# The routing path's gating product as two GpSimd instructions, its tanh first in ScalarE's step

## The chip, the cores and the metric

One core of one Trainium2 chip runs the whole program in one launch. The metric is device time in microseconds. The kernel before took 1074.8 us in the median of 3 runs (1069.62 to 1075.97).

## The reference, cut to what matters

Four sequences of 512 tokens with 512 features go through two layers. Layer 0 mixes the side input along time (a bidirectional weighted average, called `ratio` here), scales it by a sigmoid of `x`, and sends it through a feed-forward network with quantised activations and ternary weights; the result is added to `x`. Layer 1 mixes the same side input with its own decay, scales it by a sigmoid of the new `x`, and sends each token to 4 of 32 experts.

```
mix0 = sigmoid(x) * (num0 / den0) * tf          # layer 0, before its network
h    = silu(bit_linear(mix0, w_gate)) * bit_linear(mix0, w_up)
x    = x + bit_linear(rms_norm(h), w_down)
mix1 = sigmoid(x) * (num1 / den1) * tf          # layer 1: the gating product of the change
logits = mix1 @ gate_w.T                        # top 4 of 32, then the experts
```

The sigmoid is computed as 1 + tanh(x/2); the factor of a half is in the ratio already. So a gating product is (tanh + 1) times a column of `ratio`.

## The kernel before, in words

Three stages follow each other. `setup` and `mix` build the two ratios, `S["ratio"][0]` for layer 0 and `S["ratio"][1]` for layer 1, each 128 partitions by 16 columns of 512. `bitnet_route`, the fused stage, runs layer 0's network and layer 1's routing over 16 tiles of 128 tokens. `experts` then gathers the routed rows.

The fused stage is a software pipeline of 20 steps, written out by hand. `Parts(i)` says which parts a step i has: the network's four chunks of tile i (`mid`, steps 0 to 15), the quantised input of tile i+1 (`front`), the second half of the network for tile i-1 (`back`, steps 1 to 16), the gating and logits of tile i-2 (`route_front`, steps 2 to 17), the choice of experts of tile i-3 (`route_back`, steps 3 to 18) and the scatter of token numbers into the lists of tile i-4 (`scatter`, from step 4). Each engine has a `step` function that issues its instructions in a fixed order; engines meet only at semaphores. The helper `done(n)` is n+4, since each counter starts at 4.

The order in a full step, with the profile's lines:

- VectorE: affine of the scores (L1058), `hidden` chunk 0 (L1040), `max` (L1062), layer 0's gating product of tile i+1 (`front_mix`, L1010), indices (L1066), `b_quant` of tile i-1 (L1124), chunk 1, **the gating product of tile i-2** (`gate`, L1030), one-hot (L1074), the maximum of tile i+1 and its scalars (L1016 to L1021), `choose` (L1079), chunk 2, `count` (L1086), `f_quant` (L1026), chunk maxima (L1045) with chunk 3 and the ranks between them, `places` (L1100, L1102), the step's scalars (L1159 to L1167), the residual sum into x of tile i-1 (L1170), `place` (L1108). The last chunk maximum needs the fourth product of GpSimd. Chunk 3 needs the second `square` of ScalarE.
- ScalarE: tanh of tile i+1 (L855), silu of chunk 0 (L890), the rounding of `hidden_ln` of tile i-1 (t2, L910), silu 1, **the tanh of tile i-2** (`mixed_tanh`, L872), `square` 0 (L896), silu 2, copy of the transposed `b_quant` (L901), copy of the transposed mixed rows (L877), rounding of tile i+1 (L859), silu 3, the second copy L901, `square` 1 and 2, a copy (L865), the scores (L882, L883), `square` 3.
- GpSimd: token numbers (L967), two scatters (indirect DMAs, L973) that wait for `place`, the product of `hidden` and the norm's weights for chunk 0 (L960), a scatter, the product for chunk 1, a scatter, the products for chunks 2 and 3, a power (L990).
- TensorE: chunks 0 to 2 (gate L787, up L792), transposes of `b_quant` (L817), transposes of the mixed rows of tile i-2 (L761, which wait for `mixed`), chunk 3, ranks (L779, L780), first half of `down` (L799), transposes of tile i+1 (L754), logits (L769), second half of `down`.
- SP: stores x of tile i when L1170 has made it (L733), then the mixed rows of the same tile when `mixed` says so (L735).

The two tanh share one buffer, `rth = th`. So L855 waits for the last gating product, and L872 for layer 0's product L1010.

Of the kernel before, what the change touches and what calls it, by code (L numbers as in the profile page):

```python
# [24 lines left out]
ALU = mybir.AluOpType  # L25
ACT = mybir.ActivationFunctionType
# [5 lines left out]
TILES = TOKENS // P  # L32
# [23 lines left out]
def done(n):  # L56
    return n + LEAD
# [510 lines left out]
def bitnet_route(nc, A, S):  # L568


    with ExitStack() as ctx:
# [3 lines left out]
        def sem(name):  # L575
            return ctx.enter_context(nc.semaphore(name))
# [4 lines left out]
        th = sb("f_tanh", [P, C], F32)  # L581
# [26 lines left out]
        gated = sem("b_front_gated")  # L608
        scaled = sem("b_scaled")
        to_done = sem("b_front_rounded")  # L610
        q_done = sem("b_front_quant")
# [5 lines left out]
        h_done = sem("b_hidden")  # L617
        sq_done = sem("b_squares")
        hp_done = sem("b_hidden_ln")
        var_done = sem("b_var")  # L620
        r_done = sem("b_rsqrt")
# [6 lines left out]
        x_done = sem("b_x")  # L628
# [4 lines left out]
        assert RANK == E * JT  # L633
        rth = th
        oT = sb("r_mixed_T", [P, CT, P], F32)
# [35 lines left out]
        rtanh = sem("r_tanh_done")  # L671
        mixed = sem("r_mixed_done")
        turned = sem("r_turned")
        oT_done = sem("r_T_done")
# [43 lines left out]
        def col(ap, i):  # L718
            return ap[:, i, :]
# [127 lines left out]
        def _(act):  # L847
# [3 lines left out]
            def front_tanh(i, par):  # L851
                act.wait_ge(x_first if i < 2 else x_rest, 16)
                act.wait_ge(scaled, done(i))
                act.wait_ge(mixed, done(i - FRONT_LAG - 1))
                nc.scalar.activation(th[:], col(S["x"], i), ACT.Tanh, scale=0.5).then_inc(tanh, 1)  # L855
# [11 lines left out]
            def mixed_tanh(r):  # L867
                act.wait_ge(x_done, done(r + 1))
                if r + FRONT_LAG + 1 < TILES:
                    act.wait_ge(gated, done(r + FRONT_LAG + 2))  # L870
                act.wait_ge(mixed, done(r))
                nc.scalar.activation(rth[:], col(S["x"], r), ACT.Tanh, scale=0.5).then_inc(rtanh, 1)  # L872

# [11 lines left out]
            def step(i, par, ii, on):  # L885
# [18 lines left out]
                if on.front:  # L904
                    front_tanh(i + 1, 1 - par)
                if on.mid:
                    chunk(0)
# [4 lines left out]
                if on.mid:  # L912
                    chunk(1)
                if on.route_front:
                    mixed_tanh(i - FRONT_LAG)
                if on.mid:
# [30 lines left out]
        def _(pool):  # L947
            for s in (hp_done, r_done, named):
                pool.sem_inc(s, LEAD)
            nc.gpsimd.iota(S["list"][:], pattern=[[0, E * JT + 1]], base=TOKENS, channel_multiplier=1).then_inc(blank, 1)  # L950
            pool.wait_ge(zeroed, 16)

            def step(i, par, ii, on):
# [22 lines left out]
                if on.scatter:  # L976
                    name_tokens()
                    scatter(0)
                    scatter(1)
                hidden(0)  # L980
                if on.scatter:
                    scatter(2)
# [12 lines left out]
        def _(dve):  # L995
            v = nc.vector
            for s in (gated, scaled, q_done, h_done, bs_done, q2_done, x_done, mixed, routed, placed):
                dve.sem_inc(s, LEAD)
# [24 lines left out]
            def front_quant(i, par):  # L1023
                dve.wait_ge(to_done, done(i + 1))
                dve.wait_ge(q_turned, done(i - 1))
                nc.vector.tensor_scalar(q[:, par, :], col(S["ratio"][0], i), -ROUND, QP, ALU.add, ALU.min).then_inc(q_done, 1)  # L1026

            def gate(r):
                dve.wait_ge(rtanh, done(r + 1))
                v.scalar_tensor_tensor(out=col(S["ratio"][1], r), in0=rth[:], scalar=1.0, in1=col(S["ratio"][1], r),  # L1030
                                       op0=ALU.add, op1=ALU.mult).then_inc(mixed, 1)

            def step(i, par, ii, on):
# [93 lines left out]
                if on.mid:  # L1127
                    chunk(1)
                if on.route_front:
                    gate(i - FRONT_LAG)  # L1130
                if on.route_back:
# [599 lines left out]
```

## Time and profile before

The profiled execution took 1076.7 us; its span, from the first to the last instruction, is 1075.0 us.

| engine | busy us | share of the span | instructions |
|---|---|---|---|
| TensorE (PE) | 920.7 | 86% | 6016 |
| VectorE (DVE) | 766.5 | 71% | 1597 |
| ScalarE (ACT) | 684.4 | 64% | 1196 |
| GpSimd (POOL) | 629.7 | 59% | 660 |

These shares are means over three stages with different limits. The fused stage goes from about 238 to 507 us. What a change in it is worth is read from its own rows: which wait ends last there. An engine's busy time can contain waiting, where an instruction has started and is held up inside.

### The profile page before, as it was taken

The numbers are of one execution on the slowest core, as the hardware profiler recorded it, in microseconds if no ns is written. First come the engines' busy times: TensorE is split into PE (matmuls) and PEld (weight loads), VectorE is DVE, ScalarE is ACT, GpSimd is POOL, SyncE is SP. The second block draws the span as 40 slices with busy tenths as digits, with TensorE's granted clock in tenths as the row PEclk, the third lists the DMA queues.
The fourth block names the chain that finished last, engine by engine and source line by source line (L and its number), as shares of the span: only waits on it lengthen the run. The fifth ranks groups of instructions, "written<-read, shape, count | busy, mean of one in ns | idle before, by whom it ended". The sixth has DMA issues, their size and how long they took to land.

```text
span 1075.0 us, 27163 instructions
## 1 busy us (share of the span) xinstructions
PE 920.7 (86%) x6016; PEld 770.8 (72%) x6017; DVE 766.5 (71%) x1597; ACT 684.4 (64%) x1196; POOL 629.7 (59%) x660
## 2 busy tenths in 40 slices
PE   4998688847899999973399999999899998899994
PEld 4998687833455555542389989898899987898883
DVE  6999699936999999985463664737467567556761
ACT  3988688976888888861554554736356456455741
POOL 3689799853467787774435545554455444455343
PEclk9999899978999999986699999999999999999998
DMA  6445443113101011111995695767768869878543
GB/s 198 158 162 175 140 138 121 59 47 131 40 30 41 30 41 41 40 40 38 285 285 97 139 246 120 191 146 170 198 136 217 207 147 256 204 159 212 122 80 49
DMA packets 107492, 143.51 MB, mean 133 GB/s; under 512 B 14848, under 2 KB 64896, under 8 KB 107296
## 3 DMA queue, kind: packets, MB, share of 16 engines
q1 hardware_dynamic: 87248, 98.88, 29.4%
q0 software_dynamic: 20176, 43.84, 20.8%
q8 instruction: 29, 0.48, 0.2%
q14 instruction: 39, 0.32, 0.1%
HBM read 112.22 MB, written 30.46 MB: 133 GB/s over the span
## 4 chain that ended last, share of the span: by engine, by line
PE 23%; DMA 12%; issue 6%; POOLq 2%; DVEq 2%; POOL 2%; DVE 1%; SPq 1%; ACTq 1%; ACT 1%
DMA out<-s_x,e_target 7%; DMA s_x<-rows,e_index 3%; PE ps_e_gate L1488 2%; PE ps_e_gate L1489 2%; PE ps_e_gate L1490 2%; PE ps_e_up L1488 2%; PE ps_e_up L1489 2%; PE ps_e_up L1490 2%; PE ps_rows_T L1479 2%; POOLq L1312 2%; DMA e_stage_gate_up<-in_L_ffn_Wu 2%; PE ps_e_out L1490 2%; PE ps_e_out L1489 2%; PE ps_e_out L1488 2%; PE ps_hidden_T L1515 1%
## 5 line engine op out<-in xcount | busy, mean ns | idle before, releaser
L1440 POOL DMA_INDIRECT out<-s_x,e_target x80 | 131.5, 1644 | 178.5 <-issue 113.1
L1424 POOL DMA_INDIRECT s_x<-rows,e_index x81 | 92.6, 1144 | 74.9 <-POOL e_index L1421 70.9
L1488 PE MATMUL ps_e_gate<-e_gate_up_high,e_rows_T_high 128*128 x320 | 115.5, 361 | 0.0
L1587 ACT ACTIVATE s_x<-ps_e_out 128x512 f32<-128x512 f32 (+1 forms) x80 | 47.3, 592 | 95.2 <-PE ps_e_out L1493 91.4
L973 POOL DMA_INDIRECT lists<-token_of,place x64 | 78.2, 1222 | 49.9 <-DVE place L1108 34.3
L960 POOL TENSOR_TENSOR hidden_ln<-hidden,s_ln 128x512 f32<-128x512 f32 x64 | 83.6, 1316 | 39.0 <-DVE hidden L1040 23.2
L1489 PE MATMUL ps_e_gate<-e_gate_up_low,e_rows_T_high 128*128 x320 | 101.3, 317 | 0.0
L1488 PE MATMUL ps_e_up<-e_gate_up_high,e_rows_T_high 128*128 x320 | 99.5, 311 | 1.9 <-DVE e_gate_up_low L1606 1.7
L1490 PE MATMUL ps_e_gate<-e_gate_up_high,e_rows_T_low 128*128 x320 | 101.0, 316 | 0.0
L1490 PE MATMUL ps_e_up<-e_gate_up_high,e_rows_T_low 128*128 x320 | 98.8, 309 | 0.0
L1489 PE MATMUL ps_e_up<-e_gate_up_low,e_rows_T_high 128*128 x320 | 98.8, 309 | 0.0
L1606 DVE TENSOR_TENSOR e_gate_up_low<-e_stage_gate_up,e_gate_up_high (+1 forms) x64 | 61.3, 958 | 50.5 <-ACT e_gate_up_high L1553 32.2
L1553 ACT ACTIVATE e_gate_up_high<-e_stage_gate_up (+1 forms) x64 | 54.2, 846 | 67.2 <-SPq L1391 32.3
L1479 PE MATMUL ps_rows_T<-s_ident,s_x 128*128 128x128 f32 x324 | 51.5, 283 | 43.5 <-DMA s_x<-rows,e_index 33.4
L1617 DVE COPY e_row_weight<-s_x 128x1 f32 x81 | 12.3, 151 | 101.6 <-issue 94.3
L1479 PEld LDWEIGHTS ps_rows_T<-s_ident,s_x 128*128 128x128 f32 x324 | 39.2, 143 | 61.7 <-issue 25.4
L332 PE MATMUL ps_den<-s_ident,forward 128*128 128x128 f32 x256 | 53.8, 293 | 34.1 <-ACT den_over_floor L374 17.2
L787 PE MATMUL ps_gate<-s_wT,f_quant_T 128*128 128x512 bf16 x256 | 67.3, 386 | 2.3 <-ACT f_quant_T L865 2.3
L332 PEld LDWEIGHTS ps_den<-s_ident,forward 128*128 128x128 f32 x256 | 40.5, 200 | 38.1 <-issue 28.6
L792 PE MATMUL ps_up<-s_wT,f_quant_T 128*128 128x512 bf16 x256 | 66.6, 383 | 0.0
L1488 PE MATMUL ps_e_out<-e_down_high,e_hidden_T_high 128*128 x160 | 63.1, 394 | 1.0 <-ACT s_x L1587 1.0
L1490 PE MATMUL ps_e_out<-e_down_high,e_hidden_T_low 128*128 x160 | 63.8, 399 | 0.0
(217 smaller groups left out, 3108.7 us busy)
## 6 DMA issues: line engine op xcount, KB each, us to landing
e_stage_gate_up<-in_L_ffn_Wg SPq DMA_DIRECT2D x32, 384.0 KB, 5.8
e_stage_gate_up<-in_L_ffn_Wu SPq DMA_DIRECT2D x32, 384.0 KB, 6.7
s_x<-in_gate_T SPq DMA_DIRECT2D x16, 512.0 KB, 5.2
s_x<-in_up_T SPq DMA_DIRECT2D x16, 512.0 KB, 5.3
s_x<-in_down_T SPq DMA_DIRECT2D x16, 512.0 KB, 4.8
e_stage_down<-in_L_ffn_Wd SPq DMA_DIRECT2D x32, 256.0 KB, 4.0
e_stage_down<-in_L_ffn_Wd SPq DMA_DIRECT2D x64, 128.0 KB, 5.1
key<-in_side_T SPq DMA_DIRECT2D x16, 256.0 KB, 5.5
```

Of the source, the lines that this page charges most:

```text
L332: nc.tensor.matmul(out[:, here], fwd[q][l][:, here], S["ident"][:], start=True, stop=False)
L787: last = nc.tensor.matmul(ps_gate[n % 2][:], qT[:, par, k, :], S["wT"][0][:, k, n * 512:(n + 1) * 512], start=(k == 0), stop=(k == CT - 1))
L792: last = nc.tensor.matmul(ps_up[n % 2][:], qT[:, par, k, :], S["wT"][1][:, k, n * 512:(n + 1) * 512], start=(k == 0), stop=(k == CT - 1))
L960: nc.gpsimd.tensor_tensor(hp[:, par, n * 512:(n + 1) * 512], h[:, n % 2, :], S["ln"][:, n * 512:(n + 1) * 512], ALU.mult).then_inc(hp_done, 1)
L973: nc.gpsimd.indirect_dma_start(S["lists"], bass.IndirectOffsetOnAxis(place[par][:, k:k + 1], 0), token[par][:], None, bounds_check=P * 512 ...
L1424: nc.gpsimd.indirect_dma_start(x[:, n, :], None, S["rows"], bass.IndirectOffsetOnAxis(idx[:, n:n + 1], 0), bounds_check=TOKENS + P - 1).th ...
L1440: nc.gpsimd.indirect_dma_start(S["out"], bass.IndirectOffsetOnAxis(to[:, n:n + 1], 0), y[:, n, :], None, bounds_check=TOKENS + P - 1, oob_ ...
L1479: last = nc.tensor.transpose(ps_x[:, k * P:(k + 1) * P], x[:, n % XS, k * P:(k + 1) * P], S["ident"][:])
L1488: nc.tensor.matmul(out, lhs_hi[:, at], rhs_hi(k), start=(k == 0), stop=False)
L1489: nc.tensor.matmul(out, lhs_hi[:, at], rhs_lo(k), start=False, stop=False)
L1490: last = nc.tensor.matmul(out, lhs_lo[:, at], rhs_hi(k), start=False, stop=(k == parts - 1 and stacked is None))
L1606: last = nc.vector.tensor_tensor(lo, src, hi.bitcast(F32), ALU.subtract)
```

## The change

The gating product leaves VectorE. GpSimd computes it in two instructions, tanh + 1 in place and then the product, after its first `hidden` product and before its third scatter; a new semaphore, `raised`, stands between the two. The tanh writes into the column of `S["ratio"][0]` of the same tile, which layer 0 has used up by then, and not into the shared buffer. So the waits that guarded the buffer go. On ScalarE the tanh moves from behind the second silu to the place behind L855, ahead of the first silu; it waits only for its x.

```diff
             def front_tanh(i, par):
                 ...
-                act.wait_ge(mixed, done(i - FRONT_LAG - 1))
                 nc.scalar.activation(th[:], col(S["x"], i), ACT.Tanh, scale=0.5).then_inc(tanh, 1)
...
             def mixed_tanh(r):
                 act.wait_ge(x_done, done(r + 1))
-                if r + FRONT_LAG + 1 < TILES:
-                    act.wait_ge(gated, done(r + FRONT_LAG + 2))
-                act.wait_ge(mixed, done(r))
-                nc.scalar.activation(rth[:], col(S["x"], r), ACT.Tanh, scale=0.5).then_inc(rtanh, 1)
+                nc.scalar.activation(col(S["ratio"][0], r), col(S["x"], r), ACT.Tanh, scale=0.5).then_inc(rtanh, 1)
...
                 if on.front:
                     front_tanh(i + 1, 1 - par)
+                if on.route_front:
+                    mixed_tanh(i - FRONT_LAG)
                 if on.mid:
                     chunk(0)
...
                 if on.mid:
                     chunk(1)
-                if on.route_front:
-                    mixed_tanh(i - FRONT_LAG)
...
+            def gate(r):
+                pool.wait_ge(rtanh, done(r + 1))
+                nc.gpsimd.tensor_scalar(col(S["ratio"][0], r), col(S["ratio"][0], r), 1.0, None, ALU.add).then_inc(raised, 1)
+                pool.wait_ge(raised, r + 1)
+                nc.gpsimd.tensor_tensor(col(S["ratio"][1], r), col(S["ratio"][0], r), col(S["ratio"][1], r), ALU.mult).then_inc(mixed, 1)
...
                 hidden(0)
+                if on.route_front:
+                    gate(i - FRONT_LAG)
                 if on.scatter:
                     scatter(2)
...
-            def gate(r):
-                dve.wait_ge(rtanh, done(r + 1))
-                v.scalar_tensor_tensor(out=col(S["ratio"][1], r), in0=rth[:], scalar=1.0, in1=col(S["ratio"][1], r),
-                                       op0=ALU.add, op1=ALU.mult).then_inc(mixed, 1)
...
-                if on.route_front:
-                    gate(i - FRONT_LAG)
                 if on.route_back:
                     one_hot()
```

## Rows read from the trace of the kernel before

**Rows 1.** Busy time by stretches: length, PE, PEld, DVE, ACT, POOL, granted clock, DMA.
```profile
160.00:180.00 20.00, 15.81 (x137) 15.32 (x136) 19.50 (x24) 14.32 (x22) 19.50 (x17) 1.00 0.40 136
...
347.00:375.00 28.00, 26.20 (x165) 14.53 (x164) 27.44 (x76) 23.13 (x45) 21.77 (x20) 1.00 0.11 39
```

**Rows 2.** Order of time, GpSimd, one step: start, duration, engine, line, [idle before].
```profile
362.08 2.01 POOL L973 DMA_INDIRECT lists<-token_of,place  x1 [2.39 <-DVE place L1108]
364.39 0.98 POOL L973 DMA_INDIRECT lists<-token_of,place  x1 [0.30 <-issue]
365.41 1.27 POOL L960 TENSOR_TENSOR hidden_ln<-hidden,s_ln 128x512 f32<-128x512 f32 x1
366.84 1.02 POOL L973 DMA_INDIRECT lists<-token_of,place  x1 [0.17 <-issue]
367.89 1.28 POOL L960 TENSOR_TENSOR hidden_ln<-hidden,s_ln 128x512 f32<-128x512 f32 x1
369.34 1.10 POOL L973 DMA_INDIRECT lists<-token_of,place  x1 [0.17 <-issue]
370.47 2.50 POOL L960 TENSOR_TENSOR hidden_ln<-hidden,s_ln 128x512 f32<-128x512 f32 x2
```

**Rows 3.** Order of time, VectorE, the same step.
```profile
360.41 0.74 DVE L1170 SCALAR_TENSOR_TENSOR s_x<-ps_down,b_scalars,s_x 128x512 f32<-128x512 f32 x1
361.07 0.15 DVE L1108 SCALAR_TENSOR_TENSOR place<-rank_high,place_f 128x4 uint32<-128x4 int32 x1
...
362.75 1.21 DVE L1124 TENSOR_SCALAR b_quant<-hidden_ln 128x2048 bf16<-128x2048 f32 x1
...
364.61 0.68 DVE L1030 SCALAR_TENSOR_TENSOR s_ratio<-f_tanh,s_ratio 128x512 f32<-128x512 f32 x1
...
370.09 0.73 DVE L1040 SCALAR_TENSOR_TENSOR hidden<-ps_up,f_scalars,silu 128x512 f32<-128x512 f32 x1
...
372.39 0.61 DVE L1100 SCALAR_TENSOR_TENSOR place_f<-expert,rank 128x4 f32<-128x4 f32 x1
...
373.24 0.68 DVE L1045 TENSOR_REDUCE chunk_max<-hidden_ln 128x1 f32<-128x512 f32 x1
...
374.84 0.74 DVE L1170 SCALAR_TENSOR_TENSOR s_x<-ps_down,b_scalars,s_x 128x512 f32<-128x512 f32 x1
```

**Rows 4.** One line's instructions: duration in ns, minimum/median/maximum, first and last start.
```profile
L1086 DVE SCALAR_TENSOR_TENSOR before<-chosen,before x16: 181/1403/1419, 296.2 to 496.0; 128x32 f32<-128x32 f32 x16
```

**Rows 5.** Order of time, ScalarE, the same step and the next step's first silu.
```profile
360.53 2.09 ACT L910 ACTIVATE hidden_ln<-hidden_ln,s_round,b_scalars 128x2048 f32<-128x2048 f32 x1 [0.74 <-DVE b_scalars L1167]
362.53 0.67 ACT L890 ACTIVATE silu<-ps_gate,f_scalars 128x512 f32<-128x512 f32 x1
363.10 0.62 ACT L872 ACTIVATE f_tanh<-s_x 128x512 f32<-128x512 f32 x1
...
366.03 0.60 ACT L877 ACTIVATE r_mixed_T<-ps_down 128x512 f32<-128x512 f32 x1 [0.22 <-PE ps_down L761]
366.93 0.82 ACT L859 ACTIVATE s_ratio<-s_ratio,s_round,f_scalars 128x512 f32<-128x512 f32 x1 [0.30 <-DVE f_scalars L1021]
...
369.12 0.62 ACT L896 ACTIVATE square_junk<-hidden 128x512 bf16<-128x512 f32 x1
...
373.53 0.69 ACT L890 ACTIVATE silu<-ps_gate,f_scalars 128x512 f32<-128x512 f32 x1 [1.09 <-PE ps_gate L787]
```

**Rows 6.** Order of time, TensorE, the same step.
```profile
365.34 0.66 PE L761 MATMUL ps_down<-s_ident,s_ratio 128*128 128x128 f32 x4 [0.26 <-DVE s_ratio L1030]
```

**Rows 7.** Order of time, VectorE, in step 3, which has no scatters.
```profile
289.11 2.13 DVE L1124 TENSOR_SCALAR b_quant<-hidden_ln 128x2048 bf16<-128x2048 f32 x1
```

**Rows 8.** Order of time, GpSimd, beside the row above.
```profile
288.48 1.68 POOL L960 TENSOR_TENSOR hidden_ln<-hidden,s_ln 128x512 f32<-128x512 f32 x1 [2.55 <-DVE hidden L1040]
```

**Rows 9.** Groups by line, GpSimd: count, busy us, mean ns, idle before.
```profile
L474 POOL TENSOR_SCALAR s_x<-s_x 128x1024 f32<-128x1024 f32 x24 | 25.1, 1044 | 2.1
```

**Rows 10.** Order of time, GpSimd, in step 17.
```profile
490.29 0.97 POOL L973 DMA_INDIRECT lists<-token_of,place  x1 [0.30 <-issue]
```

More of the change, by code:

```diff
@@ L633, in bitnet_route @@
         assert RANK == E * JT
-        rth = th
         oT = sb("r_mixed_T", [P, CT, P], F32)
@@ L672, in bitnet_route @@
         mixed = sem("r_mixed_done")
+        raised = sem("r_tanh_raised")
         turned = sem("r_turned")
@@ L947, in _ @@
         def _(pool):
-            for s in (hp_done, r_done, named):
+            for s in (hp_done, r_done, named, mixed):
                 pool.sem_inc(s, LEAD)
@@ L996, in _ @@
             v = nc.vector
-            for s in (gated, scaled, q_done, h_done, bs_done, q2_done, x_done, mixed, routed, placed):
+            for s in (gated, scaled, q_done, h_done, bs_done, q2_done, x_done, routed, placed):
                 dve.sem_inc(s, LEAD)
```

## The prediction

> **What bounds the kernel now.** I read the page first, then the stage that the change touches by stretches, then one step of it engine by engine in order of time. In the stretch from 347 to 375 us [rows 1] VectorE is busy 27.44 of 28.00 us, TensorE 26.20, ScalarE 23.13 and GpSimd only 21.77. By that table VectorE sets the pace and GpSimd has room. The order of time says otherwise, and the reader is to see why.
>
> Call X the start of the residual sum (L1170), at 360.41; it returns at 374.84, so a step is 14.43 us [rows 3]. Follow what ends last. `place` (L1108) runs 361.07 to 361.22. The first scatter is GpSimd's next work and starts at 362.08, X+1.67. From there to the end of the fourth `hidden` product, 370.47+2.50 = 372.97, GpSimd waits for no other engine: its gaps are 0.30 or 0.17 of issue [rows 2]. The last `chunk_max` follows at 373.24, 0.27 later, and X returns 1.60 after that [rows 3]. In sum 0.81 + 0.86 + 10.89 + 0.27 + 1.60 = 14.43: the whole step. GpSimd's only real wait, 2.39 for `place` [rows 2], is part of this ring and no spare room. VectorE's 98% is partly waiting inside instructions: `count` (L1086) takes 181 ns at its shortest and 1403 in the median [rows 4], and L1100, a product over four columns, takes 0.61 us and ends with GpSimd's last product [rows 2, 3]. The product that the change removes (364.61 to 365.29) lies beside the ring.
>
> **What is removed.** Sixteen VectorE products of 0.68 us [rows 3], 10.9 us in all. I credit nothing: what comes behind on VectorE waits for GpSimd's products in any case, so L1086 and its neighbours wait longer by what is saved. The waits that go from the two tanh on ScalarE had cost nothing that rows show: before the old tanh at 363.10 there is no idle time [rows 5].
>
> **What the tanh does where it goes.** It has to wait for x of tile i-2, which is L1170 of the step before; that ends at X+0.74. In ScalarE's queue the first silu of the step and the rounding of `hidden_ln` (t2, L910) now stand behind that wait. Before, this silu ended 0.62 before X (373.53+0.69 = 374.22 against 374.84) and t2 began at X+0.12 [rows 3, 5]. A successor on ScalarE starts 0.1 before the end of the one ahead of it (362.53 against 362.62 [rows 5]). So the tanh begins at X+0.77, the silu at 0.77+0.52 = 1.29, t2 at 1.29+0.57 = 1.86, and t2 ends at 1.86+2.09 = 3.95. `b_quant` (L1124), which starts at X+2.34 now [rows 3], can't start before X+3.98. Late next: the transposes of `b_quant` on TensorE, and VectorE's second chunk.
>
> **What GpSimd gets.** Two instructions between the first product and the third scatter. The product has the operands and shape of `hidden` (L960), 1.27 us [rows 2]. The addition isn't in this stage; the nearest row is an instruction of the same kind with two operations (minimum, maximum) over 1024 columns, 1044 ns [rows 9]. Half of it, 0.52, is the floor and 1.04 the ceiling; I take 0.6, near the floor, since the columns are half. With 0.1 for the wait between the two, the pair costs 1.97 (1.9 to 2.4).
>
> Their place in time, from X: the first scatter starts at 1.67. It took 2.01 us because L1124 ran beside it: it ended at 364.09, 0.13 after L1124, while the later scatters take 0.98 to 1.10 [rows 2, 3]. L1124 is now late enough to miss it, so it ends at 2.65, the second scatter at 2.65+0.30+0.98 = 3.93, and the first `hidden` product is ready to start at 3.97. That is the moment at which L1124 is ready. The two don't run side by side: at 289.11 L1124 met a GpSimd product that ran from 288.48 to 290.16, and took 2.13 us in place of 1.21 [rows 3, 7, 8]. So the three GpSimd instructions and L1124 stand one behind another: 3.97 + 1.27 + 1.21 + 1.97 = 8.42. This is G, the end of the gating product; now it is 365.29, X+4.88 [rows 3]. If L1124 costs them nothing, G is 7.21.
>
> The Trainium skill (SBUF — State Buffer, Who interferes with whom) says that VectorE and GpSimd share one port pair under an exclusive lock, for a two-port form or one with two SBUF inputs, and that whoever issues first keeps it for the whole instruction. By that rule the saving on the scatter is paid back on `hidden` and G is the larger of the two values; the 2.13 us agree.
>
> **From G to the next X**, two ways. GpSimd: the old first product ended at 366.68 and X came 8.16 later [rows 2, 3], which gives 8.42+8.16 = 16.58. TensorE and ScalarE: the transposes of the mixed rows start 0.05 after the product [rows 3, 6], the copy 0.69 later, the second `square` 3.09 after the copy, less the 0.30 of waiting in front of L859, is 2.79 [rows 5, 6]; with 0.72 for that square and its accumulator read (0.62 in the row and an estimated 0.1) and 0.03 the last chunk of VectorE starts at G+4.28. From that chunk to X is 374.84-370.09 = 4.75, less 0.46 for L1100's wait: 4.29 [rows 3]. X comes back at 8.42+8.57 = 17.0. Today this second way has 9.55-8.57, about 1 us, of slack; G moves by 3.5, so it gets a wait. In TensorE's queue the fourth chunk, both halves of `down` and the logits stand behind that wait. I take 16.9, **+2.45 us a step**. From below: G at 7.21 gives 7.21+8.5 = 15.7, +1.3. From above: if L1124 also pushes VectorE's one-hot and maximum behind GpSimd's pair, the rounding L859 starts some 0.5 later, 17.4, +3.0.
>
> **Sum.** Steps 4 to 15 have chunks, gate and scatters: 12 x 2.45 = 29.4 (15.6 to 36). Steps 2 and 3 have a gate and no scatters; between nothing and 2.45 each, half: 2.5. In step 16 t2 waits for the tanh but for no silu: from X+0.12 to X+1.29, 1.2, and the gate still ends after the transposes: 1.5. In step 17 GpSimd's scatters follow each other with 0.30 of issue [rows 10] until the stage's lists are done, so the pair's 2.0 is added whole. Together 35.4. The stores of `rows` on SP start later by the same, hidden by the ten us until SP's next tile. The profiled execution took 1076.7 us (span 1075.0 and 1.7 around it), 0.2% over the median 1074.8; on the profile's own time this is 1112, on the median **1110 us**.
>
> **Rivals.** *VectorE is the bound* (faster, chance 0.05): if its 98% were all work, each step would lose 0.68, 16 x 0.68 = 10.9, and the time is 1064 to 1067. For it: rows 1. Against it: rows 2 and 4. It decides if `place` follows without GpSimd's last product ahead of it, that is if GpSimd ends a step over 2 us before the last `chunk_max`. The Trainium skill (Perfetto Trace Analysis, Optimizing Scalar/DVE Operations) says that with VectorE saturated, moving work even to GpSimd may pay, and warns of the shared port in the same place; the waits in rows 4 bear out the warning.
>
> *L1124 costs GpSimd nothing* (0.15): it starts just ahead of `hidden` beside the second scatter, and G is 7.21. Then 12 x 1.3 + 4.5 = 20, 1095 us.
>
> *The gate hides* (0.07): the ring closes elsewhere, and the 1.03 that the first scatter saves, with VectorE's 0.59 between starts, pay for most of 1.97; 0.35 a step, 4 to 6 us, 1080. Against it: nothing of VectorE's saving lies in the ring.
>
> *TensorE's clock falls* (0.03): TensorE now idles under 1 us in a step and would idle an estimated 4 of 17 (in front of the transposes of `b_quant`, in front of those of the mixed rows, and at the end). At 1.2 GHz what lies between the transposes and the last `down`, some 7 us, doubles, 12 x 7 = 84 more, 1194. Against it: from 160 to 180 us it was busy 15.81 of 20 with the granted clock at 1.00 [rows 1].
>
> **Numbers.** The forecast has 0.70, its own range 1097 to 1122. For 8 in 10 the range goes down to the second rival and up to the upper bound of the step with tail: 1088 to 1126. Within 1% (about what a measurement here can tell from no change) takes the hidden gate and part of the first rival: faster 0.04, same 0.08, slower 0.88.
>
> **What would show it.** Steps of 16 to 17.4 us between starts of L1170; t2 at about X+1.9; L1124 at X+4 or later, next to a GpSimd product; the first scatter near 1.0; TensorE idle in front of the mixed transposes with GpSimd as releaser. It is wrong if the steps stay under 14.8, or if GpSimd shows waits for `hidden` on VectorE between its products.

## The result and the profile after

The changed kernel takes 1162.2 us in the median of six runs (1160.5 to 1165.8), the kernel before 1074.5 us beside it (six runs, 1069.6 to 1076.3). The ratio is 1.082, with a 95% interval of 1.079 to 1.085. It is slower, as forecast, but by 88 us and not by 35; the forecast was 1110 us, its range 1088 to 1126. The profiled execution took 1160.5 us, its span 1158.8, so 83.8 more span than before.

All of it lies in the fused stage. In what follows X is again the start of the residual sum, which is L1167 in the changed kernel; the stage has sixteen of them, X1 to X16.

| stretch | before, us | after, us | more | forecast |
|---|---|---|---|---|
| X1 to X3 (2 steps, no scatters) | 29.63 | 37.81 | 8.2 | 2.5 |
| X3 to X15 (12 steps) | 173.10 | 245.65 | 72.6 | 29.4 |
| X15 to X16 | 11.58 | 15.23 | 3.7 | 3.5 with what follows |

Together that is 84.4 us. What lies ahead of X1 took 1.4 us less than before, and what follows X16 took 0.9 more; the forecast's 3.5 stands against 3.7 and that 0.9.

A full step takes 20.49 us where it took 14.43, and 16.9 were forecast. One of them, from 371.13 to 391.62, engine by engine. First ScalarE and VectorE of the kernel after in order of time (start, duration, engine, line, tile, and in brackets the idle time before and who ended it):

```profile
371.90 0.63 ACT L868 ACTIVATE s_ratio<-s_x 128x512 f32<-128x512 f32 x1 [2.15 <-DVE s_x L1167]
372.44 0.67 ACT L886 ACTIVATE silu<-ps_gate,f_scalars 128x512 f32<-128x512 f32 x1
373.01 2.08 ACT L908 ACTIVATE hidden_ln<-hidden_ln,s_round,b_scalars 128x2048 f32<-128x2048 f32 x1
...
383.44 0.69 ACT L886 ACTIVATE silu<-ps_gate,f_scalars 128x512 f32<-128x512 f32 x1 [0.41 <-PE ps_gate L787]
```

```profile
371.13 0.74 DVE L1167 SCALAR_TENSOR_TENSOR s_x<-ps_down,b_scalars,s_x 128x512 f32<-128x512 f32 x1
...
375.12 2.70 DVE L1123 TENSOR_SCALAR b_quant<-hidden_ln 128x2048 bf16<-128x2048 f32 x1 [0.37 <-ACT hidden_ln L908]
...
385.85 0.75 DVE L1039 SCALAR_TENSOR_TENSOR hidden<-ps_up,f_scalars,silu 128x512 f32<-128x512 f32 x1 [1.77 <-POOL hidden_ln L962]
...
389.76 0.16 DVE L1156 TENSOR_REDUCE b_scalars<-square_sums 128x1 f32<-128x4 f32 x1 [1.44 <-ACT square_junk L892]
...
391.62 0.74 DVE L1167 SCALAR_TENSOR_TENSOR s_x<-ps_down,b_scalars,s_x 128x512 f32<-128x512 f32 x1
```

The tanh stands where it was forecast: it starts at X+0.77, t2 (L908) at X+1.88 instead of X+0.12 [rows 5], `b_quant` (L1123) at X+3.99 instead of X+2.34 [rows 3]. `b_quant` takes 2.70 us instead of 1.21. GpSimd of the same step shows beside what:

```profile
372.80 1.08 POOL L975 DMA_INDIRECT lists<-token_of,place  x1 [2.40 <-DVE place L1107]
374.19 1.25 POOL L975 DMA_INDIRECT lists<-token_of,place  x1 [0.30 <-DVE hidden L1039]
375.46 1.27 POOL L962 TENSOR_TENSOR hidden_ln<-hidden,s_ln 128x512 f32<-128x512 f32 x1
376.69 2.48 POOL L951 TENSOR_SCALAR s_ratio<-s_ratio 128x512 f32<-128x512 f32 x1
379.26 1.26 POOL L953 TENSOR_TENSOR s_ratio<-s_ratio 128x512 f32<-128x512 f32 x1
```

The first scatter is short (1.08, where it took 2.01 [rows 2]), since `b_quant` no longer runs beside it. `b_quant` waits until the `hidden` product ends at 376.73 and runs until 377.82; the new addition (L951) starts at 376.69, is held until that moment, and needs 1.35 more. The gating product L953 ends at 380.52, X+9.39. What this does to TensorE is what the forecast had put at nothing:

```profile
374.19 1.03 PE L792 MATMUL ps_up<-s_wT,f_quant_T 128*128 128x512 bf16 x4
377.88 1.07 PE L817 MATMUL ps_back_T<-s_identb,b_quant 128*128 128x128 bf16 x16 [2.67 <-DVE b_quant L1123]
380.58 1.11 PE L761 MATMUL ps_down<-s_ident,s_ratio 128*128 128x128 f32 x4 [1.63 <-POOL s_ratio L953]
381.49 1.91 PE L787 MATMUL ps_gate<-s_wT,f_quant_T 128*128 128x512 bf16 x4
383.19 1.91 PE L792 MATMUL ps_up<-s_wT,f_quant_T 128*128 128x512 bf16 x4
...
385.61 2.10 PE L799 MATMUL ps_down<-s_wT,b_quant_T 128*128 128x512 bf16 x8
...
388.63 1.89 PE L799 MATMUL ps_down<-s_wT,b_quant_T 128*128 128x512 bf16 x8
```

TensorE waits 2.67 us for `b_quant`, works for about a microsecond and waits 1.63 us for the gating product. Before the first wait four products of a chunk take 1.03 us, behind the second 1.91. The transposes between the two waits still take 1.07, as they do in the trace of the kernel before. The 1.91 is the lower of its two levels, 1.2 instead of 2.4 GHz; the windows of the kernel after (length, busy time of each engine, granted clock, DMA) say the same:

```profile
160.00:180.00 20.00, 17.24 (x138) 16.92 (x137) 19.93 (x24) 15.10 (x22) 19.51 (x18) 0.91 0.41 136
...
347.00:375.00 28.00, 23.70 (x124) 12.48 (x123) 20.03 (x57) 17.28 (x32) 16.67 (x16) 0.88 0.08 29
...
420.00:480.00 60.00, 47.47 (x236) 25.48 (x236) 45.18 (x112) 36.16 (x66) 40.78 (x37) 0.83 0.08 27
```

From 347 to 375 us the clock was 1.00 before [rows 1] and is 0.88 now; from 420 to 480 it was 0.97 and is 0.83.

### The profile page after: what moved, and what is told of

The parts are those of the page before. It is cut to its first block and busy times, and to the rows that moved or that the text cites. A ratio compares the mean times of both kernels' runs of the same rounds, so it can differ in the third digit from the quotient of the medians.

```text
span 1158.8 us, 27163 instructions
## 1 busy us (share of the span) xinstructions
PE 958.4 (83%) x6016; PEld 789.0 (68%) x6017; DVE 779.7 (67%) x1581; ACT 686.8 (59%) x1196; POOL 678.1 (59%) x692
## 5 line engine op out<-in xcount | busy, mean ns | idle before, releaser
L975 POOL DMA_INDIRECT lists<-token_of,place x64 | 70.1, 1096 | 50.7 <-DVE place L1107 36.4
L787 PE MATMUL ps_gate<-s_wT,f_quant_T 128*128 128x512 bf16 x256 | 79.7, 442 | 3.4 <-ACT f_quant_T L864 2.3
L1039 DVE SCALAR_TENSOR_TENSOR hidden<-ps_up,f_scalars,silu 128x512 f32<-128x512 f32 x64 | 47.8, 747 | 51.6 <-POOL hidden_ln L962 19.4
L332 PE MATMUL ps_den<-s_ident,forward 128*128 128x128 f32 x256 | 54.0, 294 | 32.3 <-DVE backward L519 16.9
L792 PE MATMUL ps_up<-s_wT,f_quant_T 128*128 128x512 bf16 x256 | 78.8, 438 | 0.0
L799 PE MATMUL ps_down<-s_wT,b_quant_T 128*128 128x512 bf16 x256 | 64.6, 397 | 0.0
```

Of the source, the lines that this page charges most:

```text
L332: nc.tensor.matmul(out[:, here], fwd[q][l][:, here], S["ident"][:], start=True, stop=False)
L787: last = nc.tensor.matmul(ps_gate[n % 2][:], qT[:, par, k, :], S["wT"][0][:, k, n * 512:(n + 1) * 512], start=(k == 0), stop=(k == CT - 1))
L792: last = nc.tensor.matmul(ps_up[n % 2][:], qT[:, par, k, :], S["wT"][1][:, k, n * 512:(n + 1) * 512], start=(k == 0), stop=(k == CT - 1))
L799: last = nc.tensor.matmul(ps_y[:], q2T[:, k, :], S["wT"][2][:, k, :], start=(k == 0), stop=(k == IT - 1))
L975: nc.gpsimd.indirect_dma_start(S["lists"], bass.IndirectOffsetOnAxis(place[par][:, k:k + 1], 0), token[par][:], None, bounds_check=P * 512 ...
```

## The experiments

Two theories stood at the start. **A**: besides the ring of the forecast, TensorE's low clock behind its two waits and a one-operation addition that is dearer than its bounds make the step 20.5 us. **B**: the ring itself was mis-sized, each half of the change costs more than its own instructions, and clock and addition ride along. A step below is the distance between two X in the full steps; the granted clock is that from 420 to 480 us.

| run | median, us | ratio, 95% | step, us | clock |
|---|---|---|---|---|
| before | 1074.5 | 1 | 14.43 | 0.97 |
| after | 1162.2 | 1.082 (1.079 to 1.085) | 20.49 | 0.83 |
| e1 late tanh | 1156.7 | 1.075 (1.072 to 1.079) | 20.48 | 0.84 |
| e2 gate on VectorE | 1125.9 | 1.047 (1.044 to 1.051) | 18.11 | 0.92 |
| e3 warm | 1132.9 | 1.055 (1.052 to 1.058) | 17.99 | 1.00 |
| e4 two operations | 1123.1 | 1.045 (1.042 to 1.047) | 17.5 to 18.7 | 0.91 |
| e5 e3 and e4 | 1124.7 | 1.045 (1.042 to 1.049) | 17.65 | 1.00 |
| e7 e5, fewer useless products | 1118.9 | 1.042 (1.038 to 1.046) | 17.48 | 1.00 |
| e8 e2, warm | 1126.3 | 1.046 (1.042 to 1.050) | 18.11 | 1.00 |
| e9 e8, maximum first | 1105.3 | 1.028 (1.025 to 1.031) | 16.84 | 1.00 |
| e10 e7, maximum first | 1128.4 | 1.049 (1.046 to 1.052) | 18.03 | 1.00 |
| e6 before, one more product | 1095.3 | 1.021 (1.018 to 1.024) | 15.73 | 0.99 |

**Is GpSimd in the ring at all?** The kernel before gets one useless GpSimd product behind the first `hidden`:

```
                 hidden(0)
+                if on.route_front:
+                    nc.gpsimd.tensor_tensor(col(S["ratio"][0], i - FRONT_LAG), S["ln"][:, 0:512], S["ln"][:, 512:1024], ALU.mult)
```

> The kernel before, with one product of 512 columns of no use (the norm's weights times themselves, into the used column of the ratio) on GpSimd behind its first hidden product, 1.27 us; no wait is added and nothing else moves. Theory: GpSimd is in the ring that sets the step, so nearly all of it is added: the step goes from 14.43 to 15.3 to 15.9, the time up by 12 to 22 us, to 1087 to 1097, and more if TensorE's clock falls. Rival, that VectorE's 98% is the bound and GpSimd has room (21.8 of 28 us busy): the step stays at 14.4 to 14.6, the time at 1073 to 1078.

Steps of 15.73: 1.29 us more for an instruction of 1.28, and GpSimd's only long wait in such a step is still that for `place` (2.39). GpSimd, busy for less of the time than VectorE or TensorE [rows 1], has no room in this step. That its queue is in the ring is shown.

**The two halves.** e1 puts the tanh back behind the second silu; e2 gives the gating product back to VectorE as one instruction.

```
-                if on.route_front:
-                    mixed_tanh(i - FRONT_LAG)
                 if on.mid:
                     chunk(0)
...
                     chunk(1)
+                if on.route_front:
+                    mixed_tanh(i - FRONT_LAG)
```

> The changed kernel with the tanh back behind the second silu (it still writes into the ratio's column and waits only for its x). Theory: both halves of the change cost by themselves, and the product on GpSimd costs more, since TensorE then waits for the mixed rows and drops to its lower clock behind that wait. The rounding of hidden_ln starts at X+0.12 again; GpSimd's pair ends at X+8 to X+8.5 in place of X+9.4; the step is 18.5 to 20 us, the time 1130 to 1155. Rival, that the early tanh is the whole loss: the step goes back to 14.4 to 15 and the time to 1075 to 1085.

```
-                if on.route_front:
-                    gate(i - FRONT_LAG)
                 if on.scatter:
                     scatter(2)
...
+            def gate(r):
+                dve.wait_ge(rtanh, done(r + 1))
+                v.scalar_tensor_tensor(out=col(S["ratio"][1], r), in0=col(S["ratio"][0], r), scalar=1.0, in1=col(S["ratio"][1], r),
+                                       op0=ALU.add, op1=ALU.mult).then_inc(mixed, 1)
...
                     chunk(1)
+                if on.route_front:
+                    gate(i - FRONT_LAG)
```

> The changed kernel with the gating product back on VectorE as one instruction (reading the ratio's column); the tanh stays first in ScalarE's step. Theory: the rounding of hidden_ln still starts 1.75 us later than before, b_quant meets GpSimd's first product, and the step is 15.5 to 17 us; TensorE's wait is one gap and its clock holds at 1.00; the time is 1090 to 1110. Rival, that all the loss is GpSimd's pair: 14.4 us a step, 1070 to 1080.

Both came out dearer than expected, and they don't add up: 6.05 us a step for GpSimd's half, 3.68 for the early tanh, 6.06 for both. In e1 `b_quant` meets the first scatter again, and GpSimd and TensorE of e1 show:

```profile
429.37 2.18 POOL L975 DMA_INDIRECT lists<-token_of,place  x1 [2.40 <-DVE place L1107]
...
434.09 1.51 POOL L951 TENSOR_SCALAR s_ratio<-s_ratio 128x512 f32<-128x512 f32 x1
```

```profile
437.00 1.12 PE L761 MATMUL ps_down<-s_ident,s_ratio 128*128 128x128 f32 x4 [4.33 <-POOL s_ratio L953]
438.34 1.49 PE L787 MATMUL ps_gate<-s_wT,f_quant_T 128*128 128x512 bf16 x3 [0.22 <-issue]
```

The addition, held by nothing, takes 1.51 us. The product ends at X+9.24 (X is 427.70), nearly where it ends in after: the microsecond of `b_quant` is paid once, on the scatter or on the products. TensorE's two waits are one of 4.33, and the clock is low behind it as well. So the early tanh is free in the full steps once GpSimd has the gate. What it costs lies mostly in the first two, where e1 has 15.08 and 15.68 and after 18.06 and 19.75. Behind the full steps e1 gains in X14 to X15 (18.34 against 20.06) and loses in X15 to X16 (16.12 against 15.23).

**The clock by itself.** e3 is the kernel after with useless products on TensorE in its two waits, twelve ahead of the transposes of `b_quant`, seven ahead of those of the mixed rows; their results are overwritten.

```
+            def warm(out, times):
+                for _ in range(times):
+                    nc.tensor.matmul(out, S["identb"][:], S["wT"][0][:, 0, 0:512], start=True, stop=True)
...
-                pe.wait_ge(mixed, done(r + 1))
                 pe.wait_ge(x_done, done(r + 1))
+                warm(ps_o[:], 7)
+                pe.wait_ge(mixed, done(r + 1))
...
                 if on.back:
+                    if on.mid and i >= FRONT_LAG:
+                        pe.wait_ge(q2T_done, done(j * 2 - 1))
+                        if i > BACK_LAG:
+                            pe.wait_ge(rchain, (i - BACK_LAG) * LINKS - 2)
+                        warm(ps_b[0][:].bitcast(F32)[:, 0:512], 12)
```

> The changed kernel with matmuls of no use in TensorE's two waits: 12 of 512 columns before the transposes of b_quant, 7 before those of the mixed rows, into banks that the transposes then overwrite. Theory: 2.6 us of the 6.1 us that a step gained are the lower clock behind the two waits; with the granted clock at 1.00 the fourth chunk takes 0.86 us per four matmuls again and not 1.7, the step falls from 20.5 to 17.9 to 18.5 and the time to 1120 to 1137. Rival, that the low clock is hidden by GpSimd's chain: the step stays at 20 to 20.5 and the time at 1155 to 1165.

The clock is 1.00 and a step 17.99: doing more on TensorE makes the step 2.50 us shorter. GpSimd and VectorE of e3:

```profile
439.48 1.27 POOL L963 TENSOR_TENSOR s_ratio<-s_ratio 128x512 f32<-128x512 f32 x1
```

```profile
431.34 0.74 DVE L1177 SCALAR_TENSOR_TENSOR s_x<-ps_down,b_scalars,s_x 128x512 f32<-128x512 f32 x1
...
449.34 0.74 DVE L1177 SCALAR_TENSOR_TENSOR s_x<-ps_down,b_scalars,s_x 128x512 f32<-128x512 f32 x1
```

The gating product ends at 440.75, X+9.41, as in after (X+9.39), and the next X comes 8.59 later, where the forecast had 8.57 at full clock. So all of the 2.50 lies behind the gating product. After's rows say where: the last chunk on VectorE starts 5.33 behind the gating product (385.85 less 380.52) where 4.28 were forecast at full clock, and L1156 waits 1.44 for the fourth square, which stands in ScalarE's queue behind copies of what TensorE now reaches late. Together 2.49. (The row of the last chunk names GpSimd's third product, which ends at 385.68. By the program the chunk needs only the second, done at 383.08, and ScalarE's second square, whose last part ends at 385.65.)

**The addition by itself.** e4 writes it with two operations, so that it is of the form that [rows 9] had:

```
-  nc.gpsimd.tensor_scalar(col(S["ratio"][0], r), col(S["ratio"][0], r), 1.0, None, ALU.add)
+  nc.gpsimd.tensor_scalar(col(S["ratio"][0], r), col(S["ratio"][0], r), 1.0, 1.0, ALU.mult, ALU.add)
```

> The changed kernel with the addition on GpSimd written with two operations, times 1 and plus 1, as the instructions of the stage before have (1.04 us for 1024 columns). Theory: it is the one-operation form that takes 1.4 to 1.5 us for 512 columns; with two it takes 0.6, the gating product ends 0.8 us earlier and the step and time fall by 0.8 and some 12 us, to 1145 to 1152. Rival, that an addition costs this in either form: the instruction takes 1.4 to 2 us when nothing holds it up and the time is 1160 to 1172.

The line's instructions by duration (minimum, median, maximum in ns), in after and in e4:

```profile
L951 POOL TENSOR_SCALAR s_ratio<-s_ratio x16: 1507/2487/2502, 276.1 to 574.3; 128x512 f32<-128x512 f32 x16
```

```profile
L951 POOL TENSOR_SCALAR s_ratio<-s_ratio x16: 635/1605/1620, 276.5 to 536.0; 128x512 f32<-128x512 f32 x16
```

The same columns with a multiplication more take 0.88 us less in the median and 0.87 at the shortest. Yet the step fell by 2.6 in the mean: TensorE's second wait shrank from 1.63 to 0.75 or less, the clock rose to 0.91, and most of what e3 had won came with it. The stretch at the lower clock begins at another place from step to step, and in some steps is missing; they take 17.5 to 18.7. The expectation had only 0.8 a step.

**Both.** e5 is e3 with the two-operation addition, e7 the same with four instead of seven useless products in the second wait:

```
-                warm(ps_o[:], 7)
+                warm(ps_o[:], 4)
```

> The changed kernel with both: the addition with two operations and the matmuls of no use in TensorE's two waits. Theory: the low clock (2.50 us of a step by the run with the warm matmuls alone) and the one-operation form (0.9 us) are the two things that the forecast's step of 16.9 us left out; with both away the step is 16.4 to 17.2, the granted clock 1.00, the time 1105 to 1120. Rival, that the two savings are the same microseconds (with the clock up the addition is hidden): 17.4 to 18 us a step, 1122 to 1132.

> The kernel after with the add written as a product with 1.0 and an add, twelve useless TensorE products in the wait for b_quant, and four (instead of seven) in the wait for the gating product; their results are overwritten. Theory: the two terms that the forecast missed are the one-operation add (about 0.9 us of a step) and TensorE's low clock behind its two waits (2.5 us). The run with both taken out and seven products came to 17.65 because its useless products ended 0.6 us after the gating product; with four they end ahead of it, so steps of 16.9 to 17.2, the granted clock 1.00 from 420 to 480 us, and 1107 to 1116. Rival (a third term is left, or four products keep the clock less well): 17.5 or more, 1121 or more.

e5 came out as its rival had it. Its seven products keep TensorE from the transposes until some 0.6 us after the gating product, so it was no fair test; e7, whose transposes follow the gating product at once, is. GpSimd of e7:

```profile
431.49 1.28 POOL L972 TENSOR_TENSOR hidden_ln<-hidden,s_ln 128x512 f32<-128x512 f32 x1
432.72 1.61 POOL L961 TENSOR_SCALAR s_ratio<-s_ratio 128x512 f32<-128x512 f32 x1
434.41 1.27 POOL L963 TENSOR_TENSOR s_ratio<-s_ratio 128x512 f32<-128x512 f32 x1
```

The gating product ends at 435.68, X+8.53 (X is 427.15), where the forecast had X+8.42; X comes 8.96 later, where it had 8.57. The step is 17.48 and not 16.9 to 17.2: beyond both terms 0.5 us is left, and both theories had a part of the truth.

**The rest.** e8 is e2 with the twelve useless products of e3's second hunk. If the clock was what made the early tanh dear there, it had to fall.

> The kernel after with the gating product back on VectorE as one instruction (the tanh still first in the step, in the ratio's column), and twelve useless TensorE products in the wait for b_quant; their results are overwritten. Without them this half took steps of 18.1 at a clock of 0.92. Theory: the early tanh alone costs the 1.5 us by which it delays t2 and b_quant, and the rest of the 3.7 is the low clock behind TensorE's wait: steps of 16.0 to 16.6 at a clock of 1.00, 1093 to 1106. Rival (the delay itself is larger than the tanh, by waits behind other queues): 17.2 or more, 1113 or more.

It did not: 18.11 us at a clock of 1.00, and 18.11 at 0.92. In e2 the low clock lies beside the path. VectorE and ScalarE of e8 show what lies on it:

```profile
436.66 2.72 DVE L1128 TENSOR_SCALAR b_quant<-hidden_ln 128x2048 bf16<-128x2048 f32 x1 [0.36 <-ACT hidden_ln L916]
...
440.63 1.35 DVE L1078 TENSOR_TENSOR one_hot<-s_iota_e,expert 128x128 f32<-128x128 f32 x1
441.91 0.67 DVE L1020 TENSOR_REDUCE f_scalars<-s_ratio 128x1 f32<-128x512 f32 x1
```

```profile
443.44 0.81 ACT L866 ACTIVATE s_ratio<-s_ratio,s_round,f_scalars 128x512 f32<-128x512 f32 x1 [1.38 <-DVE f_scalars L1025]
```

one_hot, whose shortest run is 0.28 us, takes 1.35 beside a GpSimd product. Behind it in VectorE's order stands the front part's maximum, and ScalarE's rounding, with the last silu behind it in its queue, waits 1.38 for that. e9 turns the two round in e8, e10 in e7:

```
+                if on.front:
+                    front_amax(i + 1, 1 - par)
                 if on.route_back:
                     one_hot()
-                if on.front:
-                    front_amax(i + 1, 1 - par)
```

> The kernel with the early tanh, the gating product on VectorE and twelve useless TensorE products (18.11 us a step), and on VectorE front_amax ahead of one_hot. Theory: one_hot, held for 1.35 us by a GpSimd product, keeps front_amax and so ScalarE's front_round, the last silu, the squares and chunk 3 back; with the order turned round front_round is released some 1.3 us earlier: steps of 16.6 to 17.1, 1104 to 1112. Rival (chunk 3 is set by something else, such as chunk 2 or the copy of b_quant's transposes): 17.8 to 18.2, 1122 to 1128.

> The whole change with the two-operation add, twelve and four useless TensorE products (17.48 us a step), and on VectorE front_amax ahead of one_hot. Theory: the half microsecond that the forecast of 16.9 still lacks is front_round behind a held one_hot; front_round then waits for the copy of the mixed tile's transposes alone: steps of 17.0 to 17.3, 1109 to 1116. Rival: no change, 17.4 to 17.5, and the rest lies with TensorE's order.

e9 did as expected: one_hot runs in 0.28, the rounding starts 1.3 us earlier, the step is 16.84, 1.27 less. So with this order the early tanh costs 2.4 us at full clock, not 3.7; the rest was the maximum behind a held one_hot. e10 did the opposite. VectorE and TensorE of e10:

```profile
438.90 2.00 DVE L1083 TENSOR_TENSOR one_hot<-s_iota_e,expert 128x128 f32<-128x128 f32 x1
441.05 0.37 DVE L1088 TENSOR_REDUCE chosen<-one_hot 128x32 f32<-128x128 f32 x1
```

```profile
441.47 0.41 PE L784 MATMUL ps_back_T<-chosen,s_tri 128*128 128x32 f32 x2 [0.78 <-DVE chosen L1088]
```

The rounding does start 0.35 us earlier in the step than in e7. But one_hot, a microsecond later, falls on the next `hidden` product and takes 2.00, and `chosen` makes TensorE wait in front of `down`. Where the last 0.5 us of e7 comes from is therefore read from rows, not shown by a run: one_hot, now beside the gating product, takes 0.91 instead of 0.28, and the rounding waits 0.25 for the scalars behind it. In e3, where the gating product comes 0.9 later, one_hot takes 0.28 and the rounding waits for nothing.

**A better order for the kernel before.** If GpSimd's queue is in the ring, what is not urgent should leave its way. Four orders of its queue were tried on the kernel before; N is the token copy, s a scatter, h a `hidden` product, p the power:

| run | GpSimd's order | step, us | ratio, 95% |
|---|---|---|---|
| before | N s0 s1 h0 s2 h1 s3 h2 h3 p | 14.43 | |
| w1 | N s0 s1 h0 h1 s2 h2 h3 s3 p | 14.38 | 0.9973 (0.9951 to 0.9995) |
| w2 (and `place` ahead of the residual sum) | N s0 s1 s2 h0 h1 s3 h2 h3 p | 16.8, 17.3 | 1.0259 (1.0231 to 1.0286) |
| w3 | N s0 s1 h0 h1 s2 h2 h3 p s3 | 13.88 | 0.9985 (0.9963 to 1.0006) |
| w5 (w3; the last full step as before) | as w3 | 13.88 | 0.9955 (0.9933 to 0.9978) |

The edit of w3 (w1 has the last two lines ahead of the power):

```
                 hidden(0)
-                if on.scatter:
-                    scatter(2)
                 hidden(1)
                 if on.scatter:
-                    scatter(3)
+                    scatter(2)
...
                     nc.gpsimd.tensor_tensor(bs[:, par, 3:4], bs[:, par, 2:3], S["mhalf"][:, 0:1], ALU.pow).then_inc(r_done, 1)
+                if on.scatter:
+                    scatter(3)
```

> The kernel before, with GpSimd's third scatter behind its second hidden product and the fourth behind the last. Theory of the ring: the last hidden product comes 1.2 us earlier from its place in GpSimd's queue, the chunk maximum can follow sooner, and VectorE's own order is the next limit: 13.8 to 14.2 a step, 1066 to 1071. Rival, that the fourth scatter then holds up the power that VectorE's scalars wait for, and the step stays: 14.3 to 14.7, 1073 to 1079.

> The kernel before, with the place made right behind the ranks and not after the residual sum, three scatters ahead of the first hidden product and the fourth behind the second. Theory of the ring: the scatters start some 2.5 us earlier against the residual sum, GpSimd no longer closes the ring, and the step falls to 13.6 to 14.2, the time to 1062 to 1070. Rival, that b_quant, which takes GpSimd's port, then meets other scatters and products and pays the gain back: 14.3 to 14.8, 1073 to 1080.

> The kernel before with GpSimd's order changed: scatters 0 and 1, hidden products 0 and 1, scatter 2, hidden products 2 and 3, the power, and scatter 3 behind the power. Theory: with scatter 3 out of the way both the second pair of hidden products and the power come earlier, and the wait of 0.49 us for the power that the order with scatter 3 ahead of it showed is gone: steps of 13.8 to 14.1, 1065 to 1070. Rival: chunk 3 and the square before it hold the step, so that the power's time doesn't matter, 14.3 to 14.4 and 1071 to 1074.

> The kernel before with scatter 3 behind the power and scatter 2 behind the second hidden product, but in the last step that has a middle part, where VectorE has no front part to fill, the order of before. Theory: the twelve steady steps keep 13.88 us, and the last full step returns from 17.21 to about 14.2, so that the gain of 6.6 us in the steady steps reaches the end: 1066 to 1070, a ratio of 0.992 to 0.996. Rival: the step is long for the late scatter before it, the step stays above 15.5 and the time at 1071 or more.

In w1 VectorE waits for the power, which stands behind scatter 3, and the step stays, as the rival had it:

```profile
371.20 0.21 DVE L1164 TENSOR_SCALAR b_scalars<-b_scalars 128x1 f32<-128x1 f32 x1 [0.49 <-POOL b_scalars L990]
```

w3 takes that away and has the expected 13.88. In w2 `place` comes early, and so do two back-to-back products that one_hot meets. VectorE and GpSimd of w2:

```profile
373.01 2.82 DVE L1073 TENSOR_TENSOR one_hot<-s_iota_e,expert 128x128 f32<-128x128 f32 x1
```

```profile
373.19 2.49 POOL L960 TENSOR_TENSOR hidden_ln<-hidden,s_ln 128x512 f32<-128x512 f32 x2
```

w3 loses what it has won in its last full step, of 17.21 us: that step has no front part, so VectorE comes to the gating product earlier, and meets the same pair; TensorE waits 2.84 us for it and goes on at the lower clock. VectorE and TensorE of w3:

```profile
459.73 3.27 DVE L1030 SCALAR_TENSOR_TENSOR s_ratio<-f_tanh,s_ratio 128x512 f32<-128x512 f32 x1
```

```profile
463.05 1.12 PE L761 MATMUL ps_down<-s_ident,s_ratio 128*128 128x128 f32 x4 [2.84 <-DVE s_ratio L1030]
463.96 1.91 PE L787 MATMUL ps_gate<-s_wT,f_quant_T 128*128 128x512 bf16 x4
```

w5 takes the old order in that step: 14.67 there and 1070.9 us in all, 0.45% under the kernel before (the interval leaves out 1). It has the lowest ratio of all, though its interval overlaps that of w1. The step is under the rival's 15.5 but over the 14.2 expected, the time 1 us over the range.

Two more steps from there missed. w4 is w3 with ScalarE's second square ahead of its second copy of `b_quant`'s transposes, w6 is w5 with the maximum ahead of one_hot (the edit of e9).

```
+                if on.mid:
+                    square(1)
                 if on.back:
                     back_copy(1)
                 if on.mid:
-                    square(1)
                     square(2)
```

> The kernel of scatter 3 behind the power, and ScalarE's second square ahead of its copy of the second half of b_quant's transposes. Theory: chunk 3's product on VectorE waited 1.11 us for that square; made first it releases the product some 0.8 us earlier, and with it the last chunk_max: steps of 13.3 to 13.9, 1057 to 1067. Rival: the copy that is now 0.8 us later delays the second half of the down projection, with which the residual sum begins, and steps stay at 14.1 or more, 1070 or more.

> The kernel of the mended late scatter, and on VectorE front_amax ahead of one_hot. Theory: one_hot is not held there (0.28 us), so front_round starts at most 0.3 us earlier, and TensorE is busy for some 97% of the step: steps of 13.6 to 13.9, 1063 to 1069. Rival: chosen, now behind front_amax, delays the ranks, and with them TensorE: 14.1 or more, 1071 or more.

w4 takes 1107.2 us, 1.030 (1.027 to 1.033), with steps of 16.2 and 17.6: one_hot met two products again and takes 2.83 us. The shift is small: one_hot starts 0.18 us ahead of the pair in nearly all of w4's full steps, and 0.19 to 0.20 ahead in those of w5, where it takes 0.28. w6 takes 1075.1, 1.001 (0.998 to 1.003), with steps of 14.66: one_hot, 1.4 us later in the queue, takes 1.41 there, and TensorE waits 0.89 for `chosen` behind it, which its rival had named. Both expectations had costed the moved instruction and not what it would run beside. That is read from rows in w2, w4 and w6, and no run tests it.

## Why the prediction was wrong

**Right**: the ring place, scatters, products, last chunk_max (e6: 1.29 us for 1.28 added); VectorE as no bound; the tanh, t2 at X+1.88 (1.86 forecast) and `b_quant` at X+3.99 (3.98); the first scatter near 1.0; `b_quant`'s microsecond moved from the scatter to the products. The rival in which it costs nothing would have had the gating product at X+7.21. For the removed VectorE product nothing was credited, and the wait inside `count` has grown, as the row of the line in after says beside [rows 4] (1403 ns in the median before); no run tested that term by itself.

```profile
L1085 DVE SCALAR_TENSOR_TENSOR before<-chosen,before x16: 193/1640/1649, 299.0 to 583.3; 128x32 f32<-128x32 f32 x16
```

**The step that failed** is the clock: the sum has TensorE at full clock behind its waits, and the lower level stands only in the fourth rival, at 0.03. That rival named the waits in front of both transposes and one at the end of the step, which did not come, put them at an estimated 4 us (2.67 and 1.63 came), and was argued away by one row: from 160 to 180 us TensorE was busy for 15.81 of 20 us at a clock of 1.00 [rows 1]. The same stretch of the kernel after, with 138 instructions of TensorE for 137, has 0.91, and is the busier, 17.24, as what runs at the lower level takes longer: that row was no evidence that the clock holds. In size the rival was wrong the other way: it doubled 7 us, and 2.50 came (e3), because the clock is back early in `down`: its first half takes 2.10 us, its second 1.89.

**A term mis-sized** is the addition: 0.6 with bounds of 0.52 and 1.04, from an instruction of two operations [rows 9]. The one-operation form takes 1.51 held by nothing, the two-operation form 0.63. The ceiling had no ground: that fewer operations don't take longer had been assumed. Of the 0.97 by which the gating product is later than X+8.42, 0.73 are the pair and 0.36 the two scatters (1.08 and 1.25 where 0.98 each was put in), less 0.12 on `b_quant`.

**The way from the gating product to the next X** was right at full clock: 8.59 in e3 for 8.57. It grows where the gating product comes earlier, to 8.96 in e7. That is near what the forecast had as its upper case, one_hot and the maximum pushed behind GpSimd's pair (17.4 a step; e7 has 17.48).

In sum, with each value at its place: 16.99 by the forecast's second way, 0.97 for the gating product and 2.53 behind it make 20.49; without the 2.53 that is 17.96, and e3 has 17.99. But the terms are not independent. At full clock the addition's 0.88 us are worth 0.34 to 0.51 (e3 against e5 and e7), at the clock of after 2.6 (after against e4), as they decide over TensorE's second wait. The first two steps missed too: 2.5 forecast, 8.2 measured, and 2.4 in e4 (15.55 and 16.45 in place of 13.84 and 15.79), whose clock over them is 1.00 where after has 0.86. So here too it is the one-operation addition with the low clock that it brings; no run separates the two there. Of the 49 us by which the three stretches of the stage went over the forecast, 12 times 3.6 = 43 are the full steps and 5.7 these two.

## What to carry to other kernels

An engine's wait is priced by its length and by what the engine runs at behind it: where a change opens gaps in front of TensorE, price the chunk behind the gap at both levels of the clock, and take no comfort from another stage. On an engine in the ring, price the exact form of an instruction; a row with other operations gives no ceiling. And before anything moves on VectorE or GpSimd, ask which GpSimd products its two-input instructions will then run beside: by their rows, that is what the expectations of w2, w3, w4, w6, e8 and e10 had left out.

## What was not expected of the hardware

**GpSimd's addition in one operation** took 1.51 us for 512 columns, and 0.63 as a product with 1.0 and an add. No run shows why.

**A VectorE instruction can be held by two GpSimd instructions in a row.** The Trainium skill (SBUF — State Buffer, Who interferes with whom) says that whoever issues first gets the shared pair for the whole instruction, and that two SBUF inputs contend with GpSimd's reads. The traces agree on who contends: one_hot, with two inputs, is held in w2, w4, e8 and e10, the maximum, with one, in none of them; `b_quant`, held in after, is of a kind that the page counts among those that can take both ports. On the order the rows settle nothing. In w2 one_hot starts at 373.01, 0.18 ahead of two products, and ends at 375.83, behind both. In w5 it starts 0.19 ahead of the same pair and is free. VectorE and GpSimd of w5:

```profile
374.81 0.28 DVE L1077 TENSOR_TENSOR one_hot<-s_iota_e,expert 128x128 f32<-128x128 f32 x1
```

```profile
375.00 2.50 POOL L960 TENSOR_TENSOR hidden_ln<-hidden,s_ln 128x512 f32<-128x512 f32 x2
```

So the start in a row need not be the moment at which an engine has the pair. A scatter of GpSimd was still running at each of these starts, and also when `b_quant` started in after: at 375.12, beside the scatter that ends at 375.44; the product behind it has its usual 1.27 while `b_quant` waits. What the rows do show is that the wait isn't over with one instruction of GpSimd. In w2 it lasts through two products, and in e10 through a scatter and a product, as one_hot starts at 438.90, twice its usual time ahead of the product. GpSimd of e10:

```profile
438.41 1.02 POOL L985 DMA_INDIRECT lists<-token_of,place  x1
439.46 1.28 POOL L972 TENSOR_TENSOR hidden_ln<-hidden,s_ln 128x512 f32<-128x512 f32 x1
```

**More work made the step shorter**: nineteen useless products of TensorE in each step brought the kernel after from 1162 to 1133 us (e3), and where a low clock lay beside what sets the step, twelve brought nothing (e2 against e8).
